# Two softmax attentions: the next unit's maximum between a unit's maximum and its subtraction on VectorE

**Profile.** One profiled execution on the slowest core, in us unless ns is written; L12 is line 12 of the kernel. 1 busy time (PEld: TensorE's weight loads), 2 busy tenths in 40 slices (PEclk: granted clock), 3 DMA queues, 4 the chain that ended last, 5 costly groups with the idle time before them and its releaser, 6 DMA issues. The chain is left out here.

```text
span 636.0 us, 16675 instructions
## 1 busy us (share of the span) xinstructions
PE 530.6 (83%) x6140; PEld 426.8 (67%) x6140; DVE 366.7 (58%) x952; ACT 335.9 (53%) x710; POOL 212.1 (33%) x480
## 2 busy tenths in 40 slices
PE   4588989997589999999999999588888887456674
PEld 3355656665389999999999999355555565324453
DVE  3257667776265234242433652168878876589983
ACT  1156556665277566564755645167666777323221
POOL 1776667753200100101001010622444321546532
PEclk9989999999789999999999999789999999689996
DMA  5860000000010000000000000000000000000000
GB/s 171 302 184 3 3 3 0 0 2 3 1 37 1 2 1 2 1 2 1 0 0 0 1 1 2 1 1 1 3 3 0 0 2 3 0 2 13 12 16 26
DMA packets 10619, 12.77 MB, mean 20 GB/s; under 512 B 1577, under 2 KB 7745, under 8 KB 10433
## 3 DMA queue, kind: packets, MB, share of 16 engines
q1 hardware_dynamic: 9472, 11.72, 5.8%
q10 hardware_dynamic: 1088, 0.26, 0.2%
HBM read 10.88 MB, written 1.10 MB: 19 GB/s over the span
## 5 line engine op out<-in xcount | busy, mean ns | idle before, releaser
L1403 ACT ACTIVATE e_hid<-e_H,b1T 128x256 f32<-128x256 f32 x256 | 100.2, 475 | 47.5 <-PE e_H L1480 47.2
L1489 PE MATMUL e_Y<-w,e_hid 128*128 128x128 f32 x1024 | 124.6, 275 | 0.0
L1489 PEld LDWEIGHTS e_Y<-w,e_hid 128*128 128x128 f32 x1024 | 119.9, 192 | 0.0
L1335 DVE SCALAR_TENSOR_TENSOR e_acc<-e_Y,e_sel,e_acc 128x128 f32<-128x128 f32 x112 | 34.1, 346 | 104.2 <-PE e_Y L1489 104.2
L944 DVE TENSOR_REDUCE b_nmax<-b_S 128x4 f32<-128x512 f32 x64 | 43.7, 683 | 28.1 <-PE b_S L1090 27.5
L1004 ACT COPY b_pT<-b_T 128x512 f32<-128x512 f32 x64 | 37.3, 582 | 26.2 <-PE b_T L1099 25.8
L1247 POOL TENSOR_SCALAR e_veps<-e_mv 128x2 f32<-128x2 f32 x7 | 1.8, 258 | 144.2 <-DVE e_mv L1286 144.2
L1099 PEld LDWEIGHTS b_T<-con,b_prob 128*128 128x128 f32 x256 | 29.1, 143 | 31.0 <-issue 15.1
L1099 PE MATMUL b_T<-con,b_prob 128*128 128x128 f32 x256 | 40.8, 283 | 10.5 <-ACT b_pT L1004 10.5
L1018 ACT ACTIVATE b_prob<-b_prob 128x512 f32<-128x512 f32 x64 | 40.5, 633 | 13.4 <-DVE b_prob L946 13.2
L946 DVE TENSOR_TENSOR b_prob<-b_S,b_nmax 128x512 f32<-128x512 f32 x64 | 44.3, 692 | 4.7
(11 more groups left out here) (289 smaller groups left out, 1174.3 us busy)
## 6 DMA issues: line engine op xcount, KB each, us to landing
rows<-modulation SPq DMA_DIRECT2D x1, 2048.0 KB, 10.8
w<-in_L_ffn_W SPq DMA_DIRECT2D x1, 2048.0 KB
gates<-modulation SPq DMA_DIRECT2D x2, 512.0 KB, 4.7
out<-x SPq DMA_DIRECT2D x8, 128.0 KB, 1.8
x<-in_L_attn_x SPq DMA_DIRECT2D x1, 896.0 KB, 7.5
wmod<-in_L_wmod SPq DMA_DIRECT2D x2, 384.0 KB, 4.7
con<-constants SPq DMA_DIRECT2D x1, 462.0 KB, 3.8
wraw<-in_L_ffn_w_down SPq DMA_DIRECT2D x1, 176.0 KB, 2.6
```

The costliest lines, as they stand in the source:

```text
L1335: last = nc.vector.scalar_tensor_tensor(acc[par][:, t, :], bankY[e % 2][:, C * t:C * t + C], sel[par][:, t, e:e + 1], b2s[:, t, :] if e == ...
L1403: nc.scalar.activation(hid[e % 2][:, c, :], bankH[c][:, 0:T * P], ACT.Gelu_apprx_tanh, bias=m["b1T"][:, HC * e + c:HC * e + c + 1]).then_i ...
L1489: last = nc.tensor.matmul(bankY[e % 2][:, C * t:C * t + C], hid[e % 2][:, c, P * t:P * t + P], m["w2"][:, HC * e + c, :], start=c == 0, st ...
```

**Old kernel.**

| | us |
|---|---|
| time, median of 3 runs | 637.69 (636.56 to 639.74) |
| the profiled execution: time, span | 637.8, 636.0 |
| busy in the span: TensorE | 530.6 (83%) |
| busy: VectorE | 366.7 (58%) |
| busy: ScalarE | 335.9 (53%) |
| busy: GpSimd | 212.1 (33%) |
| layer 0, 48 maxima (L513) / 48 subtractions (L515), busy | 32.6 / 33.2 |
| layer 1, 64 maxima (L944) / 64 subtractions (L946), busy | 43.7 / 44.3 |

**Reference program.**

```python
# layer 0: windows of 32 keys (own block and the one before), 16 heads of 8,
# and a second attention over 64 pooled latents, 8 heads of 8
sc = where(mask, einsum('bhnid,bhnjd->bhnij', Qb, Kw) / sqrt(D), -inf)
out = einsum('bhnij,bhnjd->bhnid', softmax(sc), Vw)
lsc = where(lmask, einsum('bhsd,bhnd->bhsn', GQ, GK) / sqrt(LAT_HD), -inf)
rem = einsum('bhsn,bhnd->bhsd', softmax(lsc), GV) @ r_out_w
out = (gl * local + gr * rem) @ w_out        # gl, gr: sigmoid gates of Q
# layer 1: windows of 64 keys (own block and the one before), 16 heads of 8
p = softmax(where(mask, qb @ k2.T * scale, -1e30)); out = (p @ v2) @ Wo.T
```

**Modification.**

`softmax_shift` is split in two. Slot k issues the maximum of unit k and then the subtraction of unit k-1. The last unit of a batch (layer 0) or of a group of four (layer 1) is subtracted in its own slot too. The maxima have a buffer for each unit and a semaphore of their own, and the subtraction waits on that. The other jobs of a slot stay where they were, behind the softmax steps of the slot.

```diff
@@ attention0, VectorE
-            link.per_pair = 2 * (NU + 4)
+            link.per_pair = 2 * 4
...
-            def softmax_shift(n, b, k, r):
-                bank = bankS[k % 4]
+            def maximum(b, k):
                 dve.wait_ge(s_scores, 3 * b + 1 + max(0, k - 3))
-                s3 = bank[:].rearrange("p (h k) -> p h k", h=8)
-                mx = nmax[:, k % 2, :]
-                link(nc.vector.tensor_reduce(mx, s3, AX, ALU.max))
+                nc.vector.tensor_reduce(nmax[:, k, :], bankS[k % 4][:].rearrange("p (h k) -> p h k", h=8), AX, ALU.max)\
+                    .then_inc(s_max, 1)
+
+            def shift_scores(n, k, r):
+                dve.wait_ge(s_max, n + 1)
                 wait(dve, s_tr, n - 3)
-                nc.vector.tensor_tensor(prob[:, r, :].rearrange("p (h k) -> p h k", h=8), s3,
-                                        mx.unsqueeze(2).to_broadcast([P, 8, 64]), ALU.subtract).then_inc(s_shift, 1)
+                nc.vector.tensor_tensor(prob[:, r, :].rearrange("p (h k) -> p h k", h=8),
+                                        bankS[k % 4][:].rearrange("p (h k) -> p h k", h=8),
+                                        nmax[:, k, :].unsqueeze(2).to_broadcast([P, 8, 64]), ALU.subtract).then_inc(s_shift, 1)
...
             def slot(b, k, par):
                 if has(b, 0, B):
-                    softmax_shift(NU * b + k, b, k, (NU * par + k) % 4)
+                    maximum(b, k)
+                    if k > 0:
+                        shift_scores(NU * b + k - 1, k - 1, (NU * par + k - 1) % 4)
+                    if k == NU - 1:
+                        shift_scores(NU * b + k, k, (NU * par + k) % 4)
                 if k == 1 and has(b - 2, 0, B):
                     scale_remote(b - 2)
@@ attention1, VectorE (maximum and shift_scores are split in the same way)
             def slot(b, k, par):
                 if has(b, 0, B):
-                    softmax_shift(NU * b + k, b, k)
+                    maximum(b, k)
+                    if k % 4 > 0:
+                        shift_scores(NU * b + k - 1, k - 1)
+                    if k % 4 == 3:
+                        shift_scores(NU * b + k, k)
                 if k == 3 and has(b, 0, B - 2):
                     stats_of(b + 2)
```

More of the change, by code:

```diff
@@ L336, in attention0 @@
         prob = sb("prob", [P, 4, 512])
-        nmax = sb("nmax", [P, 2, 8])
+        nmax = sb("nmax", [P, NU, 8])
         pT = sb("pT", [P, NU, 512])
@@ L361, in attention0 @@
             "dve_chain", "pool_chain"]]
+        s_max = sem("maxima_ready")
         s_lat, s_ones, s_placed, s_turned, s_taken = [sem(n) for n in [
@@ L852, in attention1 @@
         prob = sb("prob", [P, 4, 512])
-        nmax = sb("nmax", [P, 2, 4])
+        nmax = sb("nmax", [P, NU, 4])
         pT = sb("pT", [P, NU, 512])
@@ L926, in _ @@
             link = Chain(dve, s_dch)
-            link.per_pair = 2 * (NU + 2)
+            link.per_pair = 2 * 2
             def stats_of(b):
@@ L937, in stats_of, with maximum, shift_scores @@
                 last.then_inc(s_mv, 1)
-            def softmax_shift(n, b, k):
-                p = k % 4
+            def maximum(b, k):
                 dve.wait_ge(s_scores, 2 * b + k // 4 + 1)
-                s3 = bankS[p][:].rearrange("p (h k) -> p h k", h=4)
-                mx = nmax[:, p % 2, :]
-                link(nc.vector.tensor_reduce(mx, s3, AX, ALU.max))
+                nc.vector.tensor_reduce(nmax[:, k, :], bankS[k % 4][:].rearrange("p (h k) -> p h k", h=4), AX, ALU.max)\
+                    .then_inc(s_max, 1)
+            def shift_scores(n, k):
+                dve.wait_ge(s_max, n + 1)
                 wait(dve, s_tr, n - 3)
-                nc.vector.tensor_tensor(prob[:, p, :].rearrange("p (h k) -> p h k", h=4), s3,
-                                        mx.unsqueeze(2).to_broadcast([P, 4, KW]), ALU.subtract).then_inc(s_shift, 1)
+                nc.vector.tensor_tensor(prob[:, k % 4, :].rearrange("p (h k) -> p h k", h=4),
+                                        bankS[k % 4][:].rearrange("p (h k) -> p h k", h=4),
+                                        nmax[:, k, :].unsqueeze(2).to_broadcast([P, 4, KW]), ALU.subtract).then_inc(s_shift, 1)
             def combine(b):
```

**After the run.** Change in run time: +5.9%.

| | before | changed |
|---|---|---|
| median time | 638.72 us | 675.96 us |
| all runs | 636.56, 637.69, 639.74, 641.29 | 671.42, 675.89, 676.03, 678.30 |
| ratio to before | | 1.059 (95% interval 1.055 to 1.063) |
| profiled execution's span | 636.0 us | 674.1 us |
| mean granted TensorE clock in it | 0.942 | 0.914 |

The time is above the predicted range of 650 to 670 us. The page of the changed kernel: the span; busy time by engine; in 40 slices, TensorE's busy tenths and its granted clock in tenths; then the costliest softmax groups (line, engine, operation, tiles, count | busy us, mean ns of one | idle us before them and what ended it).

What follows compares the result with a forecast made beforehand. Chains crossing three engines in program order, not VectorE's busy time, were taken to bound both attentions. 637.7 + 21 (layer 0, batches 2 to 7) + 2 (batch 1) + 1 (layer 1) = 662 us; predicted 661, range 650 to 670.

Steps and rivals of the forecast that it cites:

- the direction: Whole kernel: slower by over 0.5%, chance 0.93; within 0.5%, 0.03; faster by over 0.5%, 0.04.
- the chain through three engines in layer 0: Layer 0: late subtractions delay ScalarE's exponentials and copies, then TensorE: latent values 2.1 us late, Y 3.2, a batch 3.5.
- TensorE's granted clock would hold: Layer 0: TensorE stays busy for more than three quarters of it, so its clock holds; no time added for it.
- layer 1, 8 to 10 us instead of 1: Layer 1's attention: a first group loses 0.4 us, a second gains 0.27; net 0.1 a batch, 1 us in all.
- 23 us for layer 0: Layer 0's attention: batches 2 to 7 lose 3.5 us each, 21 in all; batch 1 about 2, batch 0 near 0.
- batch 0, put near 0: Layer 0, first batch: the change adds near 0 us.
- which subtractions matter: Layer 0: unit 1's behind scale_remote, unit 3's behind scale_local; last maximum and two subtractions raise 3.2 us to 3.5.
- The strongest alternative, 615 us: Both attentions: delays fall into misread slack, 0.2 us counts for each of 112 units, 22 us off; faster: chance 0.04.

**Why the prediction was too low: TensorE's clock fell, and layer 1 cost more.**

**The main cause of the measured loss.** In layer 0 the change issues each subtraction but a batch's last one slot late, behind the other jobs of VectorE's slot, some of which wait for TensorE. The exponential waits for its subtraction, ScalarE runs in program order, and the copies that free TensorE's banks stand behind the exponential; one of TensorE's latent products waits for a subtraction directly. With the subtractions of four of the six units put back into their own slots the kernel took 647.3 us against 676.0, which is 28.7 of the 37.2 us lost (26.9 if each is held against the kernel before as timed beside it, 637.0 and 638.7). The time came back in three steps of nearly the same size: 9.6 us for unit 1's, which goes ahead of `scale_remote` (VectorE scales the latent result of an earlier batch), 9.7 for unit 3's, ahead of `scale_local` (the same for the local result), 9.4 for the two others. The rest is layer 1: with the interleaving in layer 0 alone the kernel took 665.8 us, 10.1 less. A part of both is TensorE's clock: with extra matmuls in its waits the changed kernel took 667.2 us, 8.8 less (7.0 against the kernels before).

**Held: the direction, and most of the chain through three engines in layer 0.** The prediction said that TensorE's latent value products start 2.1 us late because ScalarE's copy of the key and query product (KQ) ends 3.4 us late behind an exponential, that TensorE's output product Y starts 3.2 us late, and that a batch grows by 3.5, from 16.0 to about 19.5. In the changed kernel, counted from the batch's first maximum, the latent value products came at 8.90 us (6.54 before) and Y at 14.77 (11.35 before), later by 2.4 and 3.4. With the clock held at 1.00, by extra matmuls in TensorE's waits, three batches in the middle took 19.40 to 19.50 us: 3.5 more in the two that had taken 15.9 to 16.0, and 2.4 more in the one that had taken 17.0, a base that the prediction did not see. One wait was not in the prediction: ahead of the latent value products TensorE stood 1.12 us for unit 1's subtraction itself, whose bank it needed for unit 5's scores, and the KQ copy then added 0.57. Both are ended by the same late subtraction, so the start came out right with a part of the path missing.

**Wrong: that TensorE's granted clock would hold.** The prediction took a busy share of over three quarters as reason enough. The changed kernel's TensorE was busy for 16.77 of 20.17 us in a batch, and its clock still went to 0.50 of full speed, the 1.2 GHz level, for 3 to 4 us. Just before, from 98.8 to 99.8 us, where it waited for the copy that Y needs, it was busy for 0.22 us. But from 90.8 to 91.8 it had been busy for only 0.09 us, and the clock stayed at 1.00 behind that for 8 us; which waits make it fall is not shown. Batches 3 to 5 took 19.86 to 21.23 us where they take 19.4 to 19.5 with the waits filled. What the Trainium skill says in TensorE: Matmul & The Clock Gate, section HAM oscillation — how this bites in real kernels, is that a wait which comes back in each pass of a loop can leave each pass to start at the halved clock. The trace agrees for layer 0, where each of batches 2 to 6 lost the clock once, and in part for layer 1, where three of six passes in the middle did. The page's case waits for DMA; here the waits were for ScalarE and VectorE.

**Wrong in size: layer 1, 8 to 10 us instead of 1.** The prediction added 0.4 us for a first group of four units and gave 0.27 back in a second. The first part held: first groups that kept the full clock took 0.37 to 0.47 us more (8.97 against 8.60 in two of them). The second did not: the seven second groups between first groups took 7.17 us where four had taken 7.34 to 7.56 and three 6.98, which gives back 0.34 us in all seven and not in each. With the three slow first groups below counted at 8.97, the order alone is therefore near 2.8 us; why the second groups give so little back is open. The larger part is the clock: TensorE's wait for the batch's normalised input grew from 0.74 to 1.10 us, and three of the first groups then ran in part at half clock and took 10.57 to 10.70 us, TensorE being busy for 8.84 us in one where it had been 7.24 for the same 114 instructions. That is 1.6 to 1.7 us each, 5 in all. With extra matmuls ahead of that wait all these groups took 8.97 us, and the stretch that holds layer 1's attention was 2.5 us longer than before instead of 8.2. Another 1.2 us lie behind the attention, in the quantised feed-forward part. They were gone in the run with the interleaving in layer 0 alone, so they come with layer 1's order; by what path is open.

**The sum.** Predicted were 23 us for layer 0 and 1 for layer 1. In one profiled execution they are 28.5 and 8.2, and 1.2 behind it. With the waits filled the two attentions added 24.9 and 2.5, and the time, 667.2 us, lay within the predicted range. So the clock took the time out of the range, and that term was put at nothing. That the 24.9 lies so near to 23 is in part luck: batch 0, put near 0, took 3.8 us more than before in that execution, and batch 3 took 2.4 more instead of 3.5.

**Not seen: which subtractions matter.** The prediction put the loss of a batch down to units 1 and 3 and 0.3 us to the last two subtractions. With units 1 and 3 back in their slots a batch of layer 0 still took 17.1 us at full clock, not 16: unit 2's late exponential held back a ScalarE copy (of the latent result, OLl), for which TensorE waited 0.77 us, and the masks waited 0.6 us behind units 4 and 5 (0.4 before). In a batch of the changed kernel TensorE does not wait for that copy, so a batch came out near the prediction with two causes named. A cure made from the same reading left the kernel at 656.6 us, with half of the whole loss still in it.

**The strongest alternative, 615 us, did not come.** It counted 0.2 us saved for each of 112 units. The saving on VectorE is real: an independent maximum starts 0.60 us behind the subtraction ahead of it, and a subtraction that waited for its own maximum started 0.81 us behind it. Little of it reaches the end: with unit 0 alone interleaved in layer 0, a batch of it took about 0.1 us less than before. The Trainium skill's VectorE: DVE Perf Modes, section The DRAIN you can't avoid, says that a semaphore behind each of a row of VectorE copies costs nothing extra. For this pair, where the second operation waits for the first, the two gaps are 0.21 us apart, and the measurement decides.

**What to carry to other kernels.**

Interleaving two steps of a chain saved a small gap on one engine here (0.2 us a unit), but a step that moves into the next slot also moves behind all that stands between, with its waits. Before moving it, follow its consumer: what else stands behind that consumer in its engine's order, and which bank or buffer that frees; and look at what the step itself frees. If units have to be interleaved, put the late step ahead of the slot's cross-engine waits; that alone took 19.3 of the 37.2 us back here. And where a change makes TensorE's waits longer, price the clock as well as the wait: here a wait that grew by 0.4 us cost 1.6 to 1.7 us more in three of the eight passes of layer 1, and the mean busy share of the stage gave no warning.

**What was unexpected of the hardware.**

In this kernel TensorE got through its work sooner by doing more. Twelve idle-time matmuls in each batch (eight in layer 0, four in layer 1), with no use for their results, took 8.8 us off a kernel of 676 us. The drop is not regular: layer 1's first groups in batches 2 and 5 (counted from 0) ran the same order as those in batches 3, 4 and 6 and kept a clock of 1.00 (8.97 us against 10.57 to 10.70). The four runs of the changed kernel spread accordingly, from 671.4 us at a mean clock of 0.930 to 678.3 at 0.909.
